# Six weight loads issued ahead of the last denominators' round trip, in a cross-attention and mixture-of-experts layer

**Trace summary.** One profiled execution on the slowest core, in us unless ns is written; L12 is line 12 of the kernel. 1 busy time (PEld: TensorE's weight loads), 2 busy tenths in 40 slices (PEclk: granted clock), 3 DMA queues, 4 the chain that ended last, 5 costly groups with the idle time before them and its releaser, 6 DMA issues. The chain is left out here.

```text
span 1494.0 us, 22860 instructions
## 1 busy us (share of the span) xinstructions
PE 1412.1 (95%) x6633; PEld 1125.8 (75%) x6633; DVE 973.0 (65%) x1587; ACT 891.7 (60%) x1645; POOL 995.8 (67%) x864
## 2 busy tenths in 40 slices
PE   4999999999999999999999999999796999999988
PEld 2787787777778777777777777788565888888755
DVE  6767667767776776777677667665664555555464
ACT  3688678668867866886786687678541222222211
POOL 4579578678868867885886788588633755555330
PEclk9999999999999999999999999999997999999999
DMA  5122113113311311321131122115361222222291
GB/s 137 29 50 77 31 43 92 43 30 86 78 29 43 93 43 29 86 78 29 44 92 43 29 72 64 30 29 198 100 200 40 72 72 73 74 72 72 83 353 72
DMA packets 56453, 112.47 MB, mean 75 GB/s; under 512 B 19845, under 2 KB 25477, under 8 KB 56081
## 3 DMA queue, kind: packets, MB, share of 16 engines
q1 hardware_dynamic: 39936, 79.34, 18.2%
q0 software_dynamic: 8992, 18.96, 4.0%
q10 hardware_dynamic: 7408, 12.72, 2.6%
HBM read 60.60 MB, written 25.08 MB: 57 GB/s over the span
## 5 line engine op out<-in xcount | busy, mean ns | idle before, releaser
L541 POOL TENSOR_TENSOR p_lo<-probs,p_hi 128x512 fp32r<-128x512 f32 x512 | 665.8, 1316 | 225.5 <-ACT p_hi L712 222.5
L1053 DVE TENSOR_REDUCE mcol<-psMS 128x1 fp32r<-128x1024 f32 x256 | 313.2, 1223 | 141.2 <-PE psMS L1446 138.8
L710 ACT ACTIVATE probs<-bank 128x512 f32<-128x512 f32 x512 | 307.3, 600 | 153.8 <-PE bank L1474 138.3
L712 ACT ACTIVATE p_hi<-bank 128x512 fp32r<-128x512 f32 x512 | 305.9, 597 | 0.0
L1473 PE MATMUL bank<-q,k 128*128 128x512 f32 x512 | 213.4, 417 | 4.7 <-DVE q L1059 4.7
L1487 PE MATMUL bank<-p_hi,v_hi 128*128 128x512 f32 x512 | 202.5, 396 | 3.3 <-POOL p_lo L541 3.3
L1474 PE MATMUL bank<-q,k 128*128 128x512 f32 x512 | 202.1, 395 | 0.0
L1489 PE MATMUL bank<-p_lo,v_hi 128*128 128x512 f32 x512 | 202.1, 395 | 0.0
L1488 PE MATMUL bank<-p_hi,v_lo 128*128 128x512 f32 x512 | 200.9, 392 | 0.0
L1446 PE MATMUL psMS<-k,q 128*128 128x512 f32 x512 | 161.8, 397 | 6.9 <-DMA q<-q 4.4
L863 ACT CAST xsT_hi<-bank 128x256 fp32r<-128x256 f32 x72 | 26.8, 372 | 206.5 <-PE bank L1647 206.5
(11 more groups left out here) (215 smaller groups left out, 2703.6 us busy)
## 6 DMA issues: line engine op xcount, KB each, us to landing
k<-k SPq DMA_DIRECT2D x64, 256.0 KB, 3.7
q<-q SPq DMA_DIRECT2D x64, 128.0 KB, 2.3
denp<-rden_dram SPq DMA_DIRECT2D x64, 128.0 KB, 2.9
w_raw<-y_dram SPq DMA_DIRECT2D x16, 512.0 KB, 14.7
xb<-in_x SPq DMA_DIRECT2D x8, 512.0 KB, 4.3
xn_dram<-xn SPq DMA_DIRECT2D x8, 512.0 KB, 4.9
xn2T_dram<-xn2T SPq DMA_DIRECT2D x8, 512.0 KB, 3.2
sT<-xn2T_dram SPq DMA_DIRECT2D x8, 512.0 KB, 5.7
```

The costliest lines, as they stand in the source:

```text
L541: nc.gpsimd.tensor_tensor(p_lo[:, n % NL, :], probs[:, n % NB, :], p_hi[:, n % NP, :].bitcast(F32), ALU.subtract).then_inc(p_lo_ok, 1)
L710: nc.scalar.activation(probs[:, n % NB, :], psS[n % 2], ACT.Exp, scale=SCALE).then_inc(exp_done, 1)
L712: nc.scalar.activation(p_hi[:, n % NP, :], psS[n % 2], ACT.Exp, scale=SCALE).then_inc(p_hi_ok, 1)
L1053: nc.vector.reduce_max(mcol[:, h % 2, t:t + 1], psMS[:], AX.X).then_inc(mx_done, 1)
```

**Starting point.**

- time, median of 3 runs: 1502.04 us (1501.41 to 1504.66)
- the profiled execution: 1495.71 us, span 1494.0 us
- TensorE busy: 1412.1 us, 95% of the span
- VectorE, ScalarE, GpSimd busy: 973.0, 891.7, 995.8 us
- TensorE busy, 1060 to 1075 us: 13.86 of 15 us, granted clock 0.89
- TensorE busy, 1075 to 1090 us: 10.25 of 15 us, granted clock 0.89
- TensorE busy, 1120 to 1136 us: 7.78 of 16 us, granted clock 0.79

**Computes.**

```python
x = x + tanh(g_xattn) * (attention(layernorm(x), ctx) @ Wo + bo)   # softmax(q k^T / 8) v, 8 heads
xf = layernorm(x).reshape(-1, 256)                                 # 4096 tokens
scores = softmax(xf @ gate_w.T)
topk_w, topk_idx = top_k(scores, 2); topk_w /= topk_w.sum(-1)
h = relu(einsum('td,efd->tef', xf, w1) + b1)                       # 8 experts
eo = einsum('tef,egf->teg', h, w2) + b2
y = einsum('te,teg->tg', comb, eo)                                 # comb holds topk_w at topk_idx
y = y + relu(xf @ ws1.T + bs1) @ ws2.T + bs2                       # shared expert
out = x + tanh(g_ffn) * y
```

**Patch.** The loop that issues the six late pieces moves from behind the wait for the last denominators (rden_in) to the front of this part of ScalarE's program, ahead of the wait for the first ten pieces and of the first nine high parts. The biases stay where they are, behind the wait for rden_in.

```diff
             def high(i):
                 nc.scalar.copy(piece(i, w1_hi, w2_hi), piece(i, w1_raw, w2_raw)).then_inc(split_hi, 1)
 
+            for i in range(E + FIRST_W2, 2 * E):
+                load_weights(i)
             act.wait_ge(w_in2[0], 16 * (E + FIRST_W2))
             for i in range(E + 1):
                 high(i)
             act.wait_ge(rden_in, 32 * BATCH * PAIRS)
-            for i in range(E + FIRST_W2, 2 * E):
-                load_weights(i)
             act.dma_start(b1r[:], b1.rearrange("e f -> (e f)").partition_broadcast(P)
                           .rearrange("p (e f) -> p e f", f=FF)).then_inc(bias_in, 16)
```

**Effect.** The edit hardly moved the run time (+0.37%).

| | before | changed |
|---|---|---|
| median of 20 runs each | 1500.18 us (1494.5 to 1505.86) | 1505.41 us (1499.9 to 1509.9) |
| ratio | | 1.0037, 95% interval 1.0025 to 1.0049 |
| the profiled execution's span | 1494.0 us | 1500.9 us |
| the six issues on ScalarE's queue, from the start of the first to the end of the last | 4.16 us | 10.01 us |

The change makes the kernel 5.2 us slower. Executions start the seam at slightly different times, so where kernels are compared by distances, these are counted from the start of TensorE's first matmul of the shared expert (L1594), 1064.71 us before and 1064.85 us after.

What follows compares the result with a forecast made beforehand. The serial chain after attention, from denominators through multiply, residual and routing to the first expert tile, was taken as bound without other slack. Round trip and issue delays, side by side, add 3.5 to 1502.0: 1505.5 us, range 1501.5 to 1509.

Steps and rivals of the forecast that it cites:

- Nothing is removed from the chain: Serial chain after attention, denominators to first expert tile: nothing in it waits for the six loads or biases; no gain.
- The prediction's added reason: Late pieces on ScalarE: the second semaphore is wanted near 1105 us, and DMA is idle again by then.
- Two delays run side by side and are not added: Seam after attention: slower round trip and later low parts overlap at VectorE, together costing 3 to 4 us, not 6.
- The issue term: ScalarE's queue: six issues, 4.2 us or about 3 undisturbed, precede the high parts; first residual tile moves to about 1087.4.
- The round trip: Reciprocals' store to DRAM and broadcast load before GpSimd's multiply: now beneath 3 MB of loads, about 3.2 us more.
- The sum: Whole kernel: 1502.0 plus 3.5 is 1505.5 us.
- the sentence that nothing behind gives back: Behind the seam: nothing returns the 3 to 4 us, except biases and last batch's stores meeting less traffic.
- The way to the other side: Small transfers pass between large packets, emptier DMA shortens issues and scatters: 1500 us; faster by over 0.2% got 0.10.

**Why the prediction was right, and where its sizes were wrong.**

**The main cause.** The six loads are issued while GpSimd's scatters of 4-byte rows are in flight, and those hold up both hardware queues. The six issues took 10.0 us (8.7 in a second trace) instead of 4.2 and now stand ahead of ScalarE's high parts, so these, VectorE's low parts and the residual tiles behind them came some 9.5 us later; side by side with it the round trip of the denominators grew by 6.7 us. With the scatters moved behind the multiply the same early issues took 4.1 us, and the kernel 1497.2 us against 1494.9 us of the kernel before, ratio 1.0011 (0.9998 to 1.0024) where the change alone has 1.0037 (1.0025 to 1.0049). With the scatters left and the trip's store held back, the issues still took 9.0 us. The scatters are not the whole of it: with them moved in both kernels, the early loads still cost 2.7 us (1497.2 against 1494.5), about half of the loss, with issues of 4.1 us ahead of the high parts.

**"Nothing is removed from the chain": right.** The late pieces were never waited for. The profile shows it beforehand: ScalarE wants them at 1105.1 us, and the last, issued at 1081.3 us, had landed by 1091.8 us at the latest (the six needed 4.0 to 10.5 us). The prediction's added reason, that DMA is idle again by 1105 us, does not hold: DMA moved 254 GB/s from 1104 to 1107 us, but for two loads of rows (sT) issued at 1101.9 us, not for the six pieces. Such a load can't win anything by landing earlier.

**"Two delays run side by side and are not added": right.** With the high parts alone made late (the loads at their old time, but ahead of the high parts) the kernel took 1505.2 us against 1494.9. With the loads left early but put between the high parts, so that the low parts end as early as before, it took 1500.9 us: VectorE then waits 5.3 us for the output product, whose multiply is 6.5 us late. Each delay alone makes most or all of the loss, and undoing one of them returns little.

**The issue term was sized at 3 to 4.2 us: too small.** This is the step that failed. It took the cost of the six issues from the kernel before, where they ran 6 us after the last scatter; moved to 1071.9 us they ran into it, and the high parts started 9.6 us later, not 3. The first residual tile came at 1094.0 us, not 1087.4. Where nothing was in flight but the scatters' small rows, the DMA engines' share of busy time (0.01 from 1072 to 1076 us before) looked like room, but ScalarE's queue stood blocked while the engines moved next to nothing: after the change the share was 0.13, at 17 GB/s, from 1072 to 1075 us. The plain price of the issues was sized well: with the scatters moved in both kernels the first residual tile came 3.1 us later.
The Trainium skill, "DMA: Bandwidth & Descriptors", "Issuing engines are not separate DMA queues", says that the time a sequencer needs to initiate a DMA "is usually small relative to the DMA itself". For most of the six the trace agrees: the median issue took 0.9 us and its load 9.9 us from issue to landing. The fourth took 3.9 us, though, and what stands ahead of the high parts is the sum of the six, 10.0 us. The section also says that DMAs of all engines run on the same 16 DMA engines and interleave; the runs agree in so far as GpSimd's scatters held up ScalarE's and the sync engine's transfers.

**The round trip was sized at 3.2 us: about half of what it cost.** The broadcast load under the weights took 7.8 us instead of 3.4, so 4.4 us more where 3.2 were forecast. The store ahead of it was given nothing and took 7.1 us instead of 4.8, until the load could be issued. With the scatters moved behind the multiply it took 1.4 us.

**The sum.** 3.5 us were forecast and 5.2 measured, so the range held. The seam, though, from the first shared matmul to the first expert tile, grew by 8.9 us in the profiled execution, over twice what the sum had for it. There 2.1 us came back in the first expert tiles, at a granted clock of 0.77 instead of 0.50 over their first 10 us; this contradicts the sentence that nothing behind gives back, but a second trace of the changed kernel has 0.51 there and gives nothing back (seam +7.3 us, measured 4.5, interval 1.8 to 6.6). With the high parts late alone the seam grew by 9.9 us and the time by 10.2, with the loads between the high parts by 6.6 and 6.0, so there the seam's growth shows in full. How much of the difference in the changed kernel is chance of the few traces stays open. That the predicted time is within 0.1 us of the measured one is luck: the base of 20 runs lies 1.9 us below the three runs it was built on.

**The way to the other side**, small transfers slipping between large packets unhurt, with the issues and scatters behind them shortened by the emptier DMA, did not happen. Both steps of the trip grew. The issues of the biases did shorten, from 1.47 and 0.58 us to 0.35 and 0.46, but nobody waited for them. GpSimd's two scatters took 1.80 and 1.92 us as before (1.81 and 1.91), so the forecast had the wrong reason for their length: it was put down to the busy DMA, but scatters issued into weight traffic of 403 GB/s took 1.01 and 0.96 us where VectorE was not computing low parts, and the multiply ahead of them 1.26 us, against 1.92 in the changed kernel. The Trainium skill, same page, "Queues, rings and completion order", has each DMA engine turn between the queues that have work, a packet at a time. By that rule the broadcast load isn't put behind all that is queued before it, and nothing in the trace contradicts it: it had landed by 1085.75 us, while the last of the weight loads, issued behind it at 1080.6, needed 8.2 us at least. But none of the runs tells it from plain order of issue, and the load was slow all the same, 7.8 us against 3.4.

**What to carry to other kernels.**

A DMA issue is work of the engine that makes it: in front of that engine's compute it is a delay, and its length must be taken from a stretch with the same neighbours, above all with the same small scatters in flight. Before a load is moved earlier, ask who waits for it; if nobody does, its earlier landing wins nothing. Where two chains meet at one instruction within a microsecond of each other, as the low parts and the output product do here, speeding one up buys little (a multiply 5.3 us earlier gave 0.4 us in the medians, not clear of noise) and slowing either costs at once.

**What the runs showed of the hardware.**

- Six 512 KB loads issued back to back took 4.1 to 4.2 us on ScalarE's queue in four kernels, but 8.7 to 10.0 us in three traces when six indirect scatters of 128 rows of 4 bytes, sent by GpSimd in the 7 us before, were landing (4.4 to 5.4 us in the median before and after the change). The DMA engines were busy to 0.13 at 17 GB/s as the stall began, so no bandwidth was short then; from 1075 to 1078 us they were busy to 0.71 at only 107 GB/s, against over 340 GB/s later. By what mechanism the scatters hold the queues was not tried.
- A 4 KB store to DRAM on the sync queue needed 1.4 us until the load that waits for it was issued, 4.4 to 4.8 us behind those scatters, and 5.5 to 7.1 us with scatters and loads.
- Eight scatters issued behind the multiply, into the weight traffic, took 10.8 and 12.6 us to land in the median of two traces, against 4.4 us for six sent while DMA was nearly idle.
- How long a scatter holds GpSimd itself goes with VectorE and not with DMA. All that took 1.80 to 1.97 us instead of 0.96 began while VectorE computed its low parts (L1198). The first line here is from the changed kernel; the second, with the loads between the high parts, is in the same traffic (403 GB/s against 402) but behind the low parts:

```profile
1087.83 1.80 POOL L553 DMA_INDIRECT ids_dram<-ids,slot_i  x1 [0.16 <-issue]
...
1087.01 1.01 POOL L553 DMA_INDIRECT ids_dram<-ids,slot_i  x1 [0.16 <-issue]
```

  GpSimd's multiply behaves alike: 1.86 to 1.92 us under the low parts, 1.26 otherwise, and the eight low parts took 10.2 us beside it and 9.2 us without. Two scatters at the start of the low parts of one trace stayed at 0.96 us, so this is not the full account, and no run was made to try it.
